# Moving two channel products into the image loop and splitting the window sums between GpSimd and VectorE

**Trace summary.** How to read it: one execution, slowest core, us unless ns; L and a number is a source line. 1 busy time by engine, 2 the same in 40 slices (tenths; PEclk the granted TensorE clock), 3 DMA queues, 4 the chain that set the end, 5 groups by cost and what they waited for, 6 DMA issues and landing times.

```text
span 185.6 us, 5885 instructions
## 1 busy us (share of the span) xinstructions
PE 141.4 (76%) x2400; PEld 75.9 (41%) x2400; DVE 146.4 (79%) x340; ACT 106.9 (58%) x211; POOL 93.2 (50%) x139
## 2 busy tenths in 40 slices
PE   0001299595998999999939999949999889989340
PEld 0001223232363436555435656525665356543330
DVE  0097992988838155999999999996999999999930
ACT  2578377997942436744854674482574486345620
POOL 8900810905051853155148678529678527647360
PEclk9999999998799999999999999988999999999855
DMA  5999999999999975989962498991999998994956
GB/s 179 409 410 410 410 409 408 409 410 386 236 251 335 207 168 187 268 244 279 251 214 86 128 341 304 308 373 66 368 348 279 396 349 331 370 366 160 351 219 226
DMA packets 25050, 54.97 MB, mean 296 GB/s; under 512 B 2112, under 2 KB 15168, under 8 KB 23488
## 3 DMA queue, kind: packets, MB, share of 16 engines
q1 hardware_dynamic: 24608, 54.14, 86.6%
q10 hardware_dynamic: 416, 0.46, 0.8%
HBM read 32.80 MB, written 21.79 MB: 294 GB/s over the span
## 4 chain that ended last, share of the span: by engine, by line
PE 41%; DVE 29%; issue 15%; POOL 5%; DMA 4%; ACT 3%; DVEq 0%; ACTq 0%; POOLq 0%
PE pf L820 14%; PE pf L747 11%; PE pt L807 8%; DVE xs L662 6%; DVE reg L656 6%; DMA cw<-cw_t_dram 4%; DVE sm L524 4%; DVE reg L644 4%; DVE bs L671 4%; PE pt L747 2%; POOL sm L289 2%; PE px L845 2%; POOL fc L308 1%; ACT junkt L458 1%; PE pf L772 1%
## 5 line engine op out<-in xcount | busy, mean ns | idle before, releaser
L820 PE MATMUL pf<-reg,cst 128*128 128x512 f32 x128 | 60.7, 618 | 0.3 <-DVE xs L662 0.2
L458 ACT ACTIVATE junkt<-xs,sm 128x1024 bf16<-128x1024 f32 x31 | 35.6, 1149 | 43.6 <-DVE xs L662 43.5
L662 DVE SCALAR_TENSOR_TENSOR xs<-pf,cst,xs 128x1024 f32<-128x1024 f32 x31 | 38.4, 1264 | 2.1 <-PE pf L820 2.0
L410 ACT ACTIVATE wa<-xs 128x1024 bf16<-128x1024 f32 x28 | 29.3, 1053 | 10.1 <-DMA xs<-x_dram 10.1
L820 PEld LDWEIGHTS pf<-reg,cst 128*128 128x128 f32 x128 | 23.6, 195 | 26.8 <-issue 26.3
L321 POOL TENSOR_TENSOR pre<-cst,sv 128x512 f32<-128x512 f32 x15 | 15.8, 1057 | 29.8 <-ACT reg L435 15.6
L644 DVE STREAM_TRANSPOSE reg<-pt 128x512 f32<-128x512 f32 x32 | 22.4, 705 | 7.8 <-issue 5.0
L747 PE MATMUL pf<-xs,junkt 128*64 128x512 f32 x96 | 26.0, 688 | 0.0
L183 POOL TENSOR_TENSOR xs<-xs,sm 128x128 f32<-128x128 f32 x58 | 21.4, 400 | 8.9 <-ACT sm L442 8.9
L671 DVE TENSOR_REDUCE bs<-xs 128x9 f32<-128x576 f32 x32 | 23.2, 732 | 0.0
L656 DVE STREAM_TRANSPOSE reg<-reg 128x256 f32<-128x256 f32 x64 | 22.8, 414 | 0.6
(11 more groups left out here) (102 smaller groups left out, 133.8 us busy)
## 6 DMA issues: line engine op xcount, KB each, us to landing
xs<-x_dram SPq DMA_DIRECT2D x16, 1024.0 KB, 18.8
fc<-fd SPq DMA_DIRECT2D x48, 306.0 KB, 4.6
out_dram<-xs SPq DMA_DIRECT2D x8, 1024.0 KB, 5.4
out_dram<-xs SPq DMA_DIRECT2D x16, 256.0 KB, 4.7
out_dram<-xs SPq DMA_DIRECT2D x8, 512.0 KB, 3.6
fd<-own SPq DMA_DIRECT2D x20, 153.0 KB, 5.7
fd<-reg SPq DMA_DIRECT2D x12, 153.0 KB, 7.9
cst<-columns_dram ACTq DMA_DIRECT2D x1, 319.0 KB, 4.3
```

The costliest lines, as they stand in the source:

```text
L410: act.activation(junkl[m % 2], plane(n, c), func, scale=scale, accum_out=dst).then_inc(s_xs, 1)
L458: act.activation(junk[m % 2], plane(n, c), ACT.Square, bias=nwb[:, c:c + 1], accum_out=accq[:, 1, m:m + 1]).then_inc(s_sq, 1)
L662: dve.scalar_tensor_tensor(out=plane(n, c), in0=pf[c][:, :], scalar=fb[:, c:c + 1], in1=plane(n, c), op0=ALU.add, op1=ALU.add, accum_out=r ...
L820: mm = pe.matmul(pf[c][:, h * HALF:(h + 1) * HALF], fw[:, 128 * c:128 * (c + 1)], y2[n % 2][:, h * HALF:(h + 1) * HALF], start=True, stop= ...
```

**Timings so far.**

| | before |
|---|---|
| time, median of 3 runs | 189.89 us (189.62 to 194.96) |
| time of the profiled execution | 187.35 us |
| span of the profiled execution | 185.6 us |
| TensorE (PE) busy | 141.4 us, 76% |
| VectorE (DVE) busy | 146.4 us, 79% |
| ScalarE (ACT) busy | 106.9 us, 58% |
| GpSimd (POOL) busy | 93.2 us, 50% |
| chain that ended last, by engine | PE 41%, DVE 29%, issue 15%, POOL 5%, DMA 4%, ACT 3% |

**Task.**

```python
x = x + conv(gn(x))
x = x + halo_attention(gn(x))

# conv, per image n
f  = relu(einsum('nchw,oc->nohw', x, cw) + conv_b)          # 256 -> 64 channels
g  = relu(einsum('nc,oc->no', x.mean((2, 3)), cw) + conv_b)
W1 = relu(a * K(g) + b * K(g).mean(0) + c)                  # 5x5 taps for every image and channel
W2 = relu(...)                                              # 3x3 taps, dilation 2
y  = concat(depthwise(f, W1), depthwise(f, W2))             # 128 channels
out = fuse_w @ y + fuse_b                                   # 128 -> 256 channels

# halo_attention: 16 blocks of 8x8 pixels, each with a 16x16 window around it
mask = window lies inside the image
sim  = where(mask, -finfo.max, sim)
out  = softmax(sim) @ v @ Wout.T + bout
```

**Modification.**

`f_pair` 6 and 7 are split into four halves (`f_half`). They use one bank of PSUM that was the third buffer of the taps' result, and stand behind the taps of images 0, 2, 4 and 6. The taps of an image now wait for both transposes of the image before.

For images 0 to 11 GpSimd adds the upper four rows of each row of blocks to the lower four (`fold_rows`), and VectorE reduces the folded rows of both planes in one instruction (`folded_sums`) in place of two reductions over all rows (`block_sums`).

For images 0 to 11, and 14 as before, ScalarE adds the vectors of the first plane (`inner_first_half`), and GpSimd those of the second. The steps of the first three chains run one image later (CHECKS), and TensorE's part in them stands behind the fusion product; so do the additions to images 0 to 7 and their stores. The buffers of the squares are no longer those of the scaled weights.

```diff
+FOLDED = 12
+HALVES = (0, 2, 4, 6)
+CHECKS = (6, 10, 13, 15)
...
-        junk = [junkt[:, 512 * b:512 * (b + 1)].bitcast(BF16) for b in range(2)]
+        junks = sb("junks", [128, 1024])
+        junk = [junks[:, 512 * b:512 * (b + 1)].bitcast(BF16) for b in range(2)]
...
-        pt = [pt0[:, :], pt12[:, 0:HALF], pt12[:, HALF:HW]]
+        pt, phalf = [pt0[:, :], pt12[:, 0:HALF]], pt12[:, HALF:HW]
         pf = [pb(f"pf{c}", HW) for c in range(NC2)]
-        fbank = [pf[0], pf[1], pt12, pf[0], pf[1], pt12, pf[1], pf[0]]
+        fbank = [pf[0], pf[1], pt12, pf[0], pf[1], pf[1]]
...
             for n in range(N):
                 if n + 2 < N:
                     copies(n + 2)
-                if 1 <= n < 4:
-                    write_f(8 + 2 * n)
-                    write_f(9 + 2 * n)
-                if 6 <= n < 14:
-                    whole(n - 6)
+                if n in (1, 4, 8):
+                    first = {1: 10, 4: 12, 8: 14}[n]
+                    write_f(first)
+                    write_f(first + 1)
+                if 7 <= n < 15:
+                    whole(n - 7)
...
+            def fold_rows(n):
+                pool.wait_ge(s_add, 2 * n + 2)
+                if n >= 1:
+                    pool.wait_ge(s_bs, 2 * n)
+                both = xs[:, n * NC2 * HW:(n + 1) * NC2 * HW].rearrange("p (c r w) -> p c r w", c=NC2, w=W)
+                half = both[:, :, 4:28, 4:28].rearrange("p c (a h r) w -> p c a h r w", a=3, h=2)
+                dst = folded.rearrange("p (c a r w) -> p c a r w", c=NC2, a=3, r=4)
+                for c in range(NC2):
+                    ins = pool.tensor_tensor(dst[:, c], half[:, c, :, 0], half[:, c, :, 1], ALU.add)
+                ins.then_inc(s_fold, 1)
...
             def inner(n):
                 for k, (i0, i1) in enumerate(CHAINS):
                     if n == i0:
                         pool.wait_ge(s_vev, k + 1)
-                inner_part(pool, n, 0)
+                if n >= FOLDED:
+                    inner_part(pool, n, 0)
                 inner_part(pool, n, 1).then_inc(s_inner, 1)
...
             for n in range(N):
                 if 2 <= n + 2 < N:
                     taps(n + 2)
-                for k, when in ((0, 5), (1, 9), (2, 13), (3, 15)):
+                if 1 <= n < FOLDED + 1:
+                    fold_rows(n - 1)
+                for k, when in enumerate(CHECKS):
                     if n == when:
                         channel_sums(k)
                         window_sums(k)
                         window_means(k)
-                if 6 <= n < 14:
-                    inner(n - 6)
+                if 7 <= n < 15:
+                    inner(n - 7)
                 if n in (14, 15):
                     inner(8 + 2 * (n - 14))
                     inner(9 + 2 * (n - 14))
...
+            def store_half(i):
+                q, h = 6 + i // 2, i % 2
+                act.wait_ge(s_hmm, i + 1)
+                act.wait_ge(s_fbias, 2 * BATCHES)
+                bias = fbias[:, q - 4:q - 3]
+                src = phalf.rearrange("p (a b u s) -> p b s a u", b=4, u=16, s=2)
+                dst = slots[q].rearrange("p (h s k w) -> p h s k w", h=4, s=2, w=PITCH)
+                for col in range(2):
+                    act.activation(dst[:, 2:4, col, 4 * h:4 * h + 4, 1:17], src[:, 0:2, col], ACT.Relu, bias=bias)
+                    ins = act.activation(dst[:, 0:2, col, 4 * h + 1:4 * h + 5, 1:17], src[:, 2:4, col], ACT.Relu,
+                                         bias=bias)
+                ins.then_inc(s_hev, 1)
...
+            def inner_first_half(n):
+                for k, (i0, i1) in enumerate(CHAINS):
+                    if n == i0:
+                        act.wait_ge(s_vev, k + 1)
+                if n < FOLDED:
+                    act.wait_ge(s_fold, n + 1)
+                for b in range(4):
+                    r0, c0 = IN0 + 8 * (b // 2), IN0 + 8 * (b % 2)
+                    block = image(plane(n, 0))[:, r0:r0 + 8, c0:c0 + 8]
+                    ins = act.activation(block, block, ACT.Identity, bias=vec[:, n, 0, b:b + 1])
+                ins.then_inc(s_innera, 1)
...
             store_f(5)
-            store_f(6)
             taps(1)
-            store_f(7)
+            store_half(0)
             for n in range(1, N):
                 if n + 1 < N:
                     taps(n + 1)
-                for k, when in ((0, 5), (1, 9), (2, 13), (3, 15)):
+                if n in HALVES:
+                    store_half(HALVES.index(n))
+                for k, when in enumerate(CHECKS):
                     if n == when:
                         group_stats(k)
                     if n == when + 1:
                         inner_vectors(k)
                 squares(n - 1)
+                if 7 <= n < 15:
+                    inner_first_half(n - 7)
+                if n in (14, 15):
+                    inner_first_half(8 + 2 * (n - 14))
+                    inner_first_half(9 + 2 * (n - 14))
             squares(N - 1)
             group_stats(4)
             inner_vectors(4)
             act.wait_ge(s_vev, 5)
-            for b in range(4):
-                block = image(plane(14, 0))[:, IN0 + 8 * (b // 2):IN0 + 8 * (b // 2) + 8, IN0 + 8 * (b % 2):IN0 + 8 * (b % 2) + 8]
-                ins = act.activation(block, block, ACT.Identity, bias=vec[:, 14, 0, b:b + 1])
-            ins.then_inc(s_innera, 1)
+            inner_first_half(14)
...
-                dve.transpose(yt[:, t * HALF:(t + 1) * HALF], pt[i % 3]).then_inc(s_t1, 1)
+                dve.transpose(yt[:, t * HALF:(t + 1) * HALF], pt[t]).then_inc(s_t1, 1)
...
+            def folded_sums(n):
+                dve.wait_ge(s_fold, n + 1)
+                if n >= 8:
+                    dve.wait_ge(s_gnw, 1)
+                src = folded[:, :].rearrange("p (a r b w) -> p a b r w", a=6, r=4, b=3)
+                m = NC2 * n % 16
+                dve.reduce_sum(bs[:, 9 * m:9 * m + 18].rearrange("p (a b) -> p a b", a=6), src, AX.XY).then_inc(s_bs, 2)
+
             for n in range(N):
                 transpose_half(n, 0)
-                if n >= 2:
-                    block_sums(n - 2, 1)
                 transpose_half(n, 1)
+                if 2 <= n < FOLDED + 2:
+                    folded_sums(n - 2)
                 order_image(n)
                 if n >= 1:
                     add(n - 1, 0)
                     add(n - 1, 1)
+                if n - 1 >= FOLDED:
                     block_sums(n - 1, 0)
+                    if n < N - 1:
+                        block_sums(n - 1, 1)
             add(N - 1, 0)
             last = NC2 * N - 1
             for h, total in enumerate((raw[:, last:last + 1], acch[:, 0:1])):
...
-            f_pair(5, (0,))
             pe.wait_ge(s_attw, 32)
             pe.wait_ge(s_fev, 4)
             for c in range(NC2):
...
             mm.then_inc(s_atm, 1)
+            f_pair(5, (0,))
...
-            f_pair(6)
+
+            def f_half(i):
+                q, h = 6 + i // 2, i % 2
+                if i:
+                    pe.wait_ge(s_hev, i)
+                else:
+                    pe.wait_ge(s_wsc, BATCHES)
+                    pe.wait_ge(s_fev, 3)
+                for c in range(NC2):
+                    for m, parts in enumerate((LO, HI)):
+                        mm = pe.matmul(phalf[parts, :], wsc[1][:, c, 2 * (q - 6) + m, :],
+                                       plane(2 * q + m, c)[:, h * HALF:(h + 1) * HALF],
+                                       start=(c == 0), stop=(c == NC2 - 1))
+                mm.then_inc(s_hmm, 1)
...
             def taps(n):
...
                     pe.wait_ge(s_w, n)
-                    pe.wait_ge(s_t1, 2 * n - 1)
+                    pe.wait_ge(s_t1, 2 * n)
                 for s in range(4):
...
-                                mm = pe.matmul(pt[(2 * n + t) % 3][32 * j:32 * j + 32, 128 * s:128 * s + 128],
+                                mm = pe.matmul(pt[t][32 * j:32 * j + 32, 128 * s:128 * s + 128],
...
             def fuse(n, c):
                 if c == 0:
                     pe.wait_ge(s_y2, n + 1)
-                if n == 0:
-                    pe.wait_ge(s_fev, 2 * BATCHES - c)
+                if n == 0 and c == 0:
+                    pe.wait_ge(s_at, 1)
+                    pe.wait_ge(s_sv, 2)
+                elif n == 0:
+                    pe.wait_ge(s_fev, 6)
                 else:
                     pe.wait_ge(s_add, 2 * n - 1 + c)
...
-            taps(0)
-            f_pair(7)
             for n in range(N):
-                if n:
-                    taps(n)
-                for k, when in ((0, 5), (1, 9), (2, 13), (3, 15)):
-                    if n == when:
-                        group_product(k)
-                    if n == when + 1:
-                        attention(k)
+                taps(n)
+                if n in HALVES:
+                    f_half(HALVES.index(n))
                 if n >= 1:
                     fuse(n - 1, 0)
```

(30 more changed lines are left out.)

**Forecast.** VectorE sets the loop's pace at 6.4 us, falling to about 5.7, level with TensorE. The loop ends 7 to 8 us earlier, less about 2 for waits and 1.3 at the end: about 4.4 gained, 185.5 us, range 182 to 189.8.

**Effect.** The edit cost 5.5% of the run time.

The changed kernel takes 197.95 us, the median of 4 runs (197.21 to 199.77), against 189.75 us before (187.74 to 194.96). The ratio is 1.055, with a 95% interval of 1.048 to 1.062: it is slower.

A forecast was written before the change was run, and what follows sets the result against it.

The forecast's parts named there:

- The step that failed: Second chain: TensorE's 2.44 us idle and the slow fusion product behind it (5.38 instead of 3.70), most of 4 us should go.
- The sum: Whole kernel: loop 7 to 8 us earlier, less about 2 for folded-row waits and 1.3 at the end, leaves about 4.4.
- VectorE's period: Image loop: additions 6.4 us apart fall to about 5.7, level with TensorE, by dropping one 0.73 us reduction for twelve images.
- The 2 us taken off for such waits: Image loop: about 2 us lost in all to VectorE waiting on the folded rows.
- The earlier start: Ahead of the image loop: it starts some 5 us earlier, as only the first half pair, about 1.8 us, precedes image 2's taps.
- the halves: Image loop: the other three half f pairs, 5.5 us, come on top of a TensorE as full as VectorE.
- the loop end 7 to 8 us earlier by TensorE's work: End of the image loop: by TensorE's work alone it could come 7 to 8 us earlier.
- The end: After the loop: 1.3 us longer, as ScalarE adds two images' vectors between the last squares.
- The other side: After each chain GpSimd's and ScalarE's fuller queues fall behind, three stalls of some 3 us, 192 us; slower by over 2%: 0.09.

**Why the prediction was wrong.**

The forecast was 185.5 us, with a range of 182 to 189.8; measured were 197.95 us, 5.5% slower than before.

**The main cause.** GpSimd's fold of image n-1 was put at the head of each period's work in an in-order queue. It waits for VectorE's addition to the newest image, and everything behind it, the channel sums of a chain and the additions to images seven back, inherits that wait and the fold's own 1.53 us, although its data were ready. TensorE, which had the group product of the chain in its own in-order queue, stood still for 3.15 and 4.46 us and then ran taps and fusion products at a lower clock. Three kernels show it. Without the folds, and with VectorE just as fast because one plane's sums were left out, the ratio to before fell from 1.055 to 1.004. With the folds alone put back into that kernel, their results read by nobody, it rose to 1.072; a part of this is not the fold's, since TensorE in its profiled execution also stopped 3.65 us for its own instructions before the first fold. With the folds kept, but behind all work for older images, it was 1.014 by the recorded ratio, or 1.026 against the times of before on that chip. So between half and three quarters of the loss came from the order in the queues alone.

**The step that failed.** The prediction said that the second chain's wait of 2.44 us and the slow fusion product behind it, 4 us together, should mostly go, because the chain came one image later and its product stood behind the fusion product. That chain's wait grew to 4.46 us instead. Both chains together cost waits of 7.6 us, taps longer by 3.5 us (3.90 and 3.67 instead of 2.03) and fusion products longer by 1.5 (4.62 and 4.26 instead of 3.70), 12.6 us in all; in the kernel before, the same two chains cost 7.0 us, a wait of 2.85 us and the 4.1 us of the second:

```profile
97.24 0.37 PE L834 MATMUL px<-sm,cst 128*128 128x16 f32 x2 [2.85 <-ACT junkt L458]
```

The sum priced the fold only by VectorE's waits for the folded rows; what it does to the rest of GpSimd's queue was put at nothing. I had looked at what the chain needs, not at what stands ahead of it in the queue of the engine that makes it. The image that the chain gained by running later was lost again to the fold, which waits for the newest image. Standing behind the fusion product did not help: the fold waits for the addition that waits for that very product, so the channel sums could not come before it.

**VectorE's period.** It was to fall from 6.4 to about 5.7 us, by one reduction of 0.73. It fell to 6.19 where nothing else disturbed: the sums of the folded rows follow the fold (1.53 us), the fold follows the addition, and VectorE was left idle for 0.47 us in between. The 2 us taken off for such waits over all images were about right (2.4), but this idle time stands in the cycle that sets the period.

**The earlier start** was put at some 5 us. The taps of image 1 began 3.6 us earlier, but those of image 5, ahead of the first chain in both kernels, 0.3 us later. First before, then after:

```profile
69.42 2.03 PE L807 MATMUL pt<-fc,reg 64*32 64x128 f32 x128
...
92.10 2.29 PE L807 MATMUL pt<-fc,reg 64*32 64x128 f32 x128
```

```profile
65.78 2.52 PE L882 MATMUL pt<-fc,reg 64*32 64x128 f32 x128 [0.79 <-DVE reg L698]
...
92.38 2.03 PE L882 MATMUL pt<-fc,reg 64*32 64x128 f32 x128
```

The two half f pairs behind images 2 and 4, 1.94 us each, ate the head start before the chains began. In that stretch of the kernel before, TensorE did not wait for VectorE: four images took it 22.7 us, 5.7 each, so a faster VectorE could not shorten it. The prediction counted the halves, but it let the loop end 7 to 8 us earlier by TensorE's work without adding this up: its own terms for TensorE, 5 us gained at the start, 5.5 lost to the halves and at most 4 gained at the chain, make 3.5. The last fusion product ended 8.3 us later (180.2 instead of 172.0 us).

**The end** was put at 1.3 us longer, for ScalarE's additions between the last squares. From the end of the last fusion product to the end of the span it took 15.1 us instead of 13.7, 1.4 longer. The size was right; only half of it, 0.7 us, had come in by the group product that waits for those squares (3.28 us after the last fusion product instead of 2.59), and the rest came behind it.

**The other side** was named, with the queues of GpSimd and ScalarE falling behind, stalls of 3 us and slower products after them, and 192 us. Its size per stall was near: 3.15 and 4.46 us, and 0.78 at the third chain. Its ground was not right: GpSimd's queue was not late because it was full, for it stood idle 34.5 us ahead of its folds, but because of the order in it, and that order could be read from the diff.

**What stays open.** How much of the loss is the wait for the channel sums alone is not shown. With only the sums moved ahead of the fold both waits were gone, but the kernel took 201.4 us; TensorE then stopped for its instructions in four images in a row and waited for copies. With 32 spare products at the start of both kernels the same move gained 9.9 us (209.0 to 199.1). With only the additions to older images moved, the times were 197.57 to 202.93 us. Moving both is what helped. Also open is why nothing is gained without the fold: with VectorE 0.73 us faster per image the kernel is only level with before. In its trace TensorE waits 5.1 us for copies in two places, with taps of 3.30 us behind the first, and its end is 2.1 us longer; the copies stand behind stores in one queue, and those stores wait for ScalarE's additions. That this is where the gain went was read from the trace and not tried.

**What to carry to other kernels.**

In an in-order queue an instruction costs its own time and the wait that it hands to all that stands behind it: before adding one, list what it waits for and what follows it, and put work whose data are old ahead of work that waits for the newest. If work is taken off a busy engine and given to another, check what else the second engine makes, here a sum of 0.20 us, and who waits for it. When removing a wait does not bring time, look for the wait that took its place before dropping the theory, and say what is then still unproven.

**What the runs showed of the hardware that was not expected.**

TensorE can stand still for its own instructions. The taps use 256 instructions in 2.03 us, and with the channel sums moved ahead of the fold it stopped for 1.10, 1.18, 2.45 and 2.72 us, always 256 instructions apart, until a 16 KB packet had come in through the DMA engines; from one such packet to the next it was 8.1 to 8.4 us there, more than the 5.6 us that an image takes TensorE without stops. With 32 spare products at the start of the changed kernel, which move these ends by 128 instructions, and no other edit, it went from 198.0 to 209.0 us, and its profile shows 8.4 us of such stops. The Trainium skill's page "Runtime: NRT & Kernel Launch", section "Instruction fetch mechanics", gives the same unit, 16 KiB blocks of 256 instructions, and calls the cost of crossing one mostly hidden; here the measurement differs, it was not hidden.

TensorE's granted clock averaged 0.66 and 0.69 in the windows with the waits of 3.15 and 4.46 us, and taps of 3.90 and 3.67 us followed. After a stretch filled with spare products the same taps took 2.03. The Trainium skill's "TensorE: Matmul & The Clock Gate", Part 1, has the two levels 1.2 and 2.4 GHz and puts the lower one down to idleness; the trace agrees.

A GpSimd addition of 128x288 elements out of strided rows took 0.797 us, against 0.40 for 128x128.
